# A 1-core decoder layer on Trainium2: output bias moved from TensorE to GpSimd, row transposition and V earlier on TensorE, ScalarE's copies reordered

## The edit

The output bias of both attention parts was a second, bf16 matmul accumulated onto the projection. Now GpSimd adds it in place to the residual input (x0 or x1) of each unit, once that unit's normed rows have been made, and VectorE's residual addition waits for it. The bias rows kept for TensorE shrink from 384 to 128 columns; the output biases are loaded over all lanes by a broadcast DMA. On TensorE the transposition of unit r+2's rows (with the context's) goes ahead of the scores of unit r, and V of unit r+1 goes from the end of the step to ahead of the projection. ScalarE copies the transposed rows first in a step, and V right behind the copy of ot.

```diff
--- before.py
+++ after.py
@@ -102,11 +102,12 @@
 
 
         TERMS, LANES = 3, 32
-        brow = sb("brow", [P, 3 * DIM])
+        brow = sb("brow", [P, DIM])
+        out_bias = sb("out_bias", [P, 2 * DIM])
         pick_of = sb("pick_of", [P, 4])
-        bhigh = sb("bhigh", [P, 3 * DIM], BF16)
-        brest = sb("brest", [P, 2, 3 * DIM])
-        bias_rows = sb("bias_rows", [P, 3 * DIM], BF16)
+        bhigh = sb("bhigh", [P, DIM], BF16)
+        brest = sb("brest", [P, 2, DIM])
+        bias_rows = sb("bias_rows", [P, DIM], BF16)
         bias_pick = sb("bias_pick", [P, BANK], BF16)
 
 
@@ -260,6 +261,7 @@
         s_ctx = [sem(f"s_ctx{n}") for n in range(2)]
         s_set, s_pset, s_cast, s_tri, s_bq = sem("s_set"), sem("s_pset"), sem("s_cast"), sem("s_tri"), sem("s_bq")
         s_pick = sem("s_pick")
+        s_out_bias, s_biased = sem("s_out_bias"), sem("s_biased")
         s_keys, s_spread, s_blank = [sem(f"s_keys{n}") for n in range(2)], [sem(f"s_spread{n}") for n in range(2)], sem("s_blank")
         s_stats, s_aggr, s_var, s_rstd, s_xn = (sem(f"s_{n}") for n in ("stats", "aggr", "var", "rstd", "xn"))
         s_xt, s_xtc, s_qkv, s_v, s_qk, s_rope, s_ropeq = (sem(f"s_{n}") for n in ("xt", "xtc", "qkv", "v", "qk", "rope", "ropeq"))
@@ -586,6 +588,19 @@
                     for half in range(2):
                         last = nc.tensor.transpose(bank(TAIL, half * P, (half + 1) * P), ot[:, half * P:(half + 1) * P], ident)
                     last.then_inc(s_o, 1)
+                if 0 <= r + 2 < UNITS:
+                    pe.wait_ge(s_xn, u + 3)
+                    wait(pe, s_vbd, u * 2 + 2)
+                    last = nc.tensor.transpose(bank(FRONT, 0, P), xn[:, par, :], ident)
+                    if r + 3 == PAIRS:
+                        pe.wait_ge(s_wx, 16 * 2)
+                    if in_b(r + 3):
+                        n = u + 3 - PAIRS
+                        pe.wait_ge(s_ctx[n % 2], n // 2 * 32 + 32)
+                        last = nc.tensor.transpose(bank(FRONT, P, 2 * P), context[:, n % 2, :], ident)
+                    last.then_inc(s_xt, 1)
+                    if r < 0:
+                        keep_busy(2, ROUTER)
                 if 0 <= r < UNITS:
                     both_scores(par)
                 if 0 <= r - 2 < UNITS:
@@ -621,28 +636,24 @@
                         last = nc.tensor.matmul(bank(ROUTER, n * EXPERTS, (n + 1) * EXPERTS), x3t[:, n * P:(n + 1) * P],
                                                 gate_w, start=True, stop=True)
                     last.then_inc(r_lg, 1)
-                if 0 <= r + 2 < UNITS:
-                    pe.wait_ge(s_xn, u + 3)
-                    wait(pe, s_vbd, u * 2 + 2)
-                    last = nc.tensor.transpose(bank(FRONT, 0, P), xn[:, par, :], ident)
-                    if r + 3 == PAIRS:
-                        pe.wait_ge(s_wx, 16 * 2)
-                    if in_b(r + 3):
-                        n = u + 3 - PAIRS
-                        pe.wait_ge(s_ctx[n % 2], n // 2 * 32 + 32)
-                        last = nc.tensor.transpose(bank(FRONT, P, 2 * P), context[:, n % 2, :], ident)
-                    last.then_inc(s_xt, 1)
-                    if r < 0:
-                        keep_busy(2, ROUTER)
+                if 0 <= r + 1 < UNITS:
+                    src, wv = (xt[:, 1 - par, :], wqkv[:, 2 * DIM:3 * DIM]) if in_a(r + 1) else (xt[:, in_ctx(u + 1), :], wx[:, 4, :])
+                    half_d = DIM // 2
+                    if r + 2 < UNITS:
+                        pe.wait_ge(s_xtc, u + 3)
+                        pe.wait_ge(s_set, 10)
+                    for b in range(2):
+                        at = FRONT * BANK + 2 * P + b * half_d
+                        for h in range(2):
+                            last = nc.tensor.matmul(ps[SPAD * h:SPAD * (h + 1), at:at + half_d], src[:, SPAD * b:SPAD * (b + 1)],
+                                                    wv[:, half_d * h:half_d * (h + 1)], start=True, stop=True)
+                    last.then_inc(s_v, 1)
                 if 0 <= r - 2 < UNITS:
-                    if r == 2:
-                        pe.wait_ge(s_bias_rows, 3)
                     fill(r)
                     pe.wait_ge(s_ytc, u - 1)
                     a = 0 if in_a(r - 2) else 1
                     to = bank(TAIL, 3 * P, 4 * P)
-                    nc.tensor.matmul(to, yt[:], wx[:, 5, :] if a else wproj, start=True, stop=False)
-                    nc.tensor.matmul(to, onesb[:], bias_rows[:, (1 + a) * DIM:(2 + a) * DIM], start=False, stop=True).then_inc(s_op, 1)
+                    nc.tensor.matmul(to, yt[:], wx[:, 5, :] if a else wproj, start=True, stop=True).then_inc(s_op, 1)
                 if 0 <= r - 1 < UNITS:
                     pe.wait_ge(s_pt, u * 2)
                     pe.wait_ge(s_vbd, u * 2)
@@ -669,21 +680,13 @@
                     if len(blocks):
                         if r + 3 == PAIRS:
                             pe.wait_ge(s_pick, 1)
+                            pe.wait_ge(s_bias_rows, 3)
                         lanes = slice(blocks[0] * P, (blocks[-1] + 1) * P)
                         nc.tensor.matmul(bank(QKV, lanes.start, lanes.stop), bias_rows[:, 0:DIM], bias_pick[:, lanes], start=True, stop=False, skip_group_check=True)
                         for n in blocks:
                             last = nc.tensor.matmul(real(bank(QKV, n * P, (n + 1) * P)), wx[:, n, :], real(xt[:, par if n < 2 else in_ctx(u + 3), :]),
                                                     start=False, stop=True, skip_group_check=True)
                     last.then_inc(s_qkv, 1)
-                if 0 <= r + 1 < UNITS:
-                    src, wv = (xt[:, 1 - par, :], wqkv[:, 2 * DIM:3 * DIM]) if in_a(r + 1) else (xt[:, in_ctx(u + 1), :], wx[:, 4, :])
-                    half_d = DIM // 2
-                    for b in range(2):
-                        at = FRONT * BANK + 2 * P + b * half_d
-                        for h in range(2):
-                            last = nc.tensor.matmul(ps[SPAD * h:SPAD * (h + 1), at:at + half_d], src[:, SPAD * b:SPAD * (b + 1)],
-                                                    wv[:, half_d * h:half_d * (h + 1)], start=True, stop=True)
-                    last.then_inc(s_v, 1)
                 if -2 <= r < 0:
                     keep_busy(3, ROUTER)
                 if 0 <= r < UNITS:
@@ -753,8 +756,8 @@
             act.dma_start(w_self[:], io["w_self"]).then_inc(s_wself, 16)
             act.wait_ge(s_set, 10)
             for n in range(TERMS):
-                act.dma_start(brow[LANES * n:LANES * n + 4, 0:DIM], io["biases"][:, 2 * DIM:].rearrange("o (m d) -> (o m) d", d=DIM)).then_inc(s_bias, 16)
-                act.dma_start(brow[LANES * n:LANES * n + 1, DIM:], io["biases"][:, 0:2 * DIM]).then_inc(s_bias, 16)
+                act.dma_start(brow[LANES * n:LANES * n + 4, :], io["biases"][:, 2 * DIM:].rearrange("o (m d) -> (o m) d", d=DIM)).then_inc(s_bias, 16)
+            act.dma_start(out_bias[:], io["biases"][:, 0:2 * DIM].partition_broadcast(P)).then_inc(s_out_bias, 16)
             act.wait_ge(s_wself, 16)
             nc.scalar.mul(bq_scaled[:], cols[:, 0:1], HD ** -0.5).then_inc(s_bq, 1)
 
@@ -770,14 +773,6 @@
 
             def step(u, r):
                 par = r % 2
-                if 0 <= r - 2 < UNITS:
-                    act.wait_ge(s_yt, u - 1)
-                    wait(act, s_op, u - 2)
-
-                    v_bias = cols[:, 2:3] if in_a(r - 2) else cols[:, 3:4]
-                    nc.scalar.activation(yt[:], bank(TAIL, 2 * P, 3 * P), ACT.Identity, bias=v_bias).then_inc(s_ytc, 1)
-                if 0 <= r - 1 < UNITS:
-                    keep_probs(u - 1, 1)
                 if 0 <= r + 2 < UNITS:
                     act.wait_ge(s_xt, u + 3)
                     wait(act, s_v, u + 1)
@@ -786,12 +781,27 @@
                         nc.scalar.copy(to, bank(FRONT, 0, 2 * P).rearrange("p (n t) -> p n t", n=2)).then_inc(s_xtc, 1)
                     else:
                         nc.scalar.copy(xt[:, par, :], bank(FRONT, 0, P)).then_inc(s_xtc, 1)
+                if 0 <= r - 2 < UNITS:
+                    act.wait_ge(s_yt, u - 1)
+                    wait(act, s_op, u - 2)
+
+                    v_bias = cols[:, 2:3] if in_a(r - 2) else cols[:, 3:4]
+                    nc.scalar.activation(yt[:], bank(TAIL, 2 * P, 3 * P), ACT.Identity, bias=v_bias).then_inc(s_ytc, 1)
+                if 0 <= r - 1 < UNITS:
+                    keep_probs(u - 1, 1)
                 if 0 <= r < UNITS:
                     exp_half(u, 0)
                 if 0 <= r - 1 < UNITS:
                     act.wait_ge(s_pv, u)
                     wait(act, s_o, u - 1)
                     nc.scalar.copy(ot[:], bank(OT_BANK, 0, 2 * P)).then_inc(s_otc, 1)
+                if 0 <= r + 1 < UNITS:
+                    if r + 1 == 0:
+                        act.wait_ge(s_pset, 7)
+                    act.wait_ge(s_v, u + 2)
+                    wait(act, s_pv, u)
```

(25 more changed lines are left out.)

## What the kernel has to compute

```python
def _layernorm(x, axis=-1, eps=1e-05):
    m = jnp.mean(x, axis=axis, keepdims=True)
    v = jnp.var(x, axis=axis, keepdims=True)
    return (x - m) / jnp.sqrt(v + eps)

# self attention: 16 heads of 8, causal
qkv = x @ W_attn + b_attn
att = jnp.where(causal, (q @ k.T) / np.sqrt(8), -jnp.inf)
y = softmax(att) @ v
return y @ W_proj + b_proj                     # output bias 1

# cross attention: rope on q and k, each row sees the last 64 positions up to its own
q = apply_rope(query @ q_w.T + q_b) * d ** -0.5
k = apply_rope(key @ k_w.T + k_b); v = value @ v_w.T + v_b
return (softmax(windowed(q @ k.T)) @ v) @ o_w.T + o_b   # output bias 2

# experts: top 2 of 8, 128 -> 512 -> 128 with exact gelu
logits = flat @ gate_w + gate_b
topv, topi = lax.top_k(logits, 2); topw = softmax(topv)
final = sum over experts of (gelu(flat @ W1e + b1e) @ W2e + b2e) * routing[:, e]

x = x + self_attention(_layernorm(x))
x = x + cross_attention(_layernorm(x), ctx)
x = x + experts(_layernorm(x))
```

## Baseline

| | |
|---|---|
| time, median of 3 runs | 295.13 us (294.18 to 295.31) |
| time of the profiled execution | 293.89 us |
| span of the profiled execution | 292.2 us |
| busy: TensorE / its weight load | 85% / 67% |
| busy: VectorE | 70% |
| busy: ScalarE | 62% |
| busy: GpSimd | 54% |
| granted TensorE clock, mean | 0.97 |
| one step in self attention, scores to scores (from 71.11 to 76.02 us) | 4.91 us |
| two steps with the router (first mask matmul at 125.70, 132.44 and 138.01 us) | 6.74 and 5.57 us |
| bias matmul L645, first and last of 32 | 24.3 and 194.3 us |

### One profiled run, no edit

How to read it: one execution, slowest core, us unless ns; L and a number is a source line. 1 busy time by engine, 2 the same in 40 slices (tenths; PEclk the granted TensorE clock), 3 DMA queues, 4 the chain that set the end, 5 groups by cost and what they waited for, 6 DMA issues and landing times. The chain is left out here.

```text
span 292.2 us, 10292 instructions
## 1 busy us (share of the span) xinstructions
PE 247.6 (85%) x3184; PEld 196.9 (67%) x3200; DVE 204.1 (70%) x775; ACT 182.3 (62%) x532; POOL 156.6 (54%) x193
## 2 busy tenths in 40 slices
PE   5979999999999999999898987757999999999000
PEld 5756766666766767766576764646998999999000
DVE  5477877777777778898898977766896466664061
ACT  2368787878776666858667586545565666666000
POOL 7688644444453133137584564564687655455261
PEclk9999999999999999999999999999999999999755
DMA  6996300000004453332533332012233222220292
GB/s 156 271 345 187 130 1 0 0 0 0 10 16 112 134 151 87 99 81 91 159 108 100 98 98 82 24 50 69 65 97 107 79 67 64 64 63 28 63 254 63
DMA packets 26140, 26.84 MB, mean 92 GB/s; under 512 B 7585, under 2 KB 19541, under 8 KB 26100
## 3 DMA queue, kind: packets, MB, share of 16 engines
q1 hardware_dynamic: 22166, 20.71, 25.4%
q0 software_dynamic: 2304, 3.98, 3.9%
q10 hardware_dynamic: 1630, 1.65, 2.0%
HBM read 19.27 MB, written 7.78 MB: 93 GB/s over the span
## 5 line engine op out<-in xcount | busy, mean ns | idle before, releaser
L1179 POOL DMA_INDIRECT expert_slots<-rows,slot x32 | 32.1, 1004 | 29.2 <-DVE slot L1024 18.6
L1301 POOL DMA_INDIRECT expert_out<-outrow,dest x35 | 34.8, 994 | 22.8 <-DVE weight L1135 14.4
L764 ACT ACTIVATE probs<-shifted 128x448 f32<-128x448 f32 x64 | 36.9, 577 | 15.7 <-DVE shifted L879 15.1
L562 PE MATMUL ps<-early,probs 128*128 128x128 f32 x256 | 40.5, 281 | 2.5 <-ACT probs L764 2.1
L874 DVE TENSOR_REDUCE top<-ps 128x16 f32<-128x896 f32 x32 | 34.9, 1090 | 8.6 <-PE ps L554 8.4
L879 DVE TENSOR_TENSOR shifted<-ps,top 128x448 f32<-128x448 f32 x64 | 39.4, 618 | 2.0 <-DVE top L874 0.2
L848 ACT ACTIVATE hidt<-ps,w_now 128x128 f32<-128x128 f32 x140 | 40.1, 376 | 0.1
L769 ACT COPY pt<-ps 128x512 f32<-128x512 f32 x64 | 37.4, 585 | 3.9 <-PE ps L562 0.8
L726 PE MATMUL ps<-xgt,w_now 128*128 128x128 f32 x280 | 38.0, 279 | 0.7 <-ACT xgt L842 0.4
L1255 POOL TENSOR_TENSOR rstd<-vareps,neghalf 128x1 f32<-128x1 f32 x32 | 17.8, 556 | 37.9 <-DVE vareps L936 36.8
L744 PE MATMUL ps<-w,hidt 128*128 x280 | 37.5, 277 | 0.0
(11 more groups left out here) (181 smaller groups left out, 521.0 us busy)
## 6 DMA issues: line engine op xcount, KB each, us to landing
kbd<-key_blocks SPq DMA_DIRECT2D x16, 448.0 KB, 3.4
w<-in_w SPq DMA_DIRECT2D x1, 2048.0 KB, 9.3
later_rows<-expert_slots SPq DMA_DIRECT2D x25, 65.0 KB, 1.8
context<-in_ctx SPq DMA_DIRECT2D x32, 28.0 KB
key_blocks<-y SPq DMA_DIRECT2D x2, 448.0 KB, 2.9
key_blocks<-qkt SPq DMA_DIRECT2D x32, 28.0 KB
y<-expert_out SPq DMA_DIRECT2D x4, 224.0 KB
y<-expert_out ACTq DMA_DIRECT2D x4, 224.0 KB
```

The costliest lines, as they stand in the source:

```text
L562: last = nc.tensor.transpose(bank(PT_BANK, m * P, (m + 1) * P), probs[:, h, 2 * m:2 * m + 2, :].rearrange("p h k -> p (h k)"), ident)
L764: nc.scalar.activation(probs[:, h, :, 0:SEQ], shifted[:, h, :, :], ACT.Exp).then_inc(s_exp, 1)
L1179: nc.gpsimd.indirect_dma_start(slots, bass.IndirectOffsetOnAxis(ap=slot[:, ring, 2 * n + rank:2 * n + rank + 1], axis=0), rows[:, ring, n, ...
L1301: nc.gpsimd.indirect_dma_start(ybuf, bass.IndirectOffsetOnAxis(ap=dest[:, n:n + 1], axis=0), outrow[:, n, :], None, bounds_check=2 * YROWS ...
```

## On the chip

Run time went up by 1.3%.

| | before | changed |
|---|---|---|
| time, median | 295.22 us (294.18 to 296.33, 4 runs) | 299.66 us (297.22 to 300.12, 4 runs) |
| ratio | | 1.0133, 95% interval 1.0067 to 1.0199 |
| span of the profiled execution | 292.2 us | 298.0 us |
| mean granted TensorE clock | 0.97 | 0.943 |

The change makes the kernel slower, by 1.3%. Timed again beside the experiments the changed kernel took 299.77 us against 296.08 us: ratio 1.015 (1.0103 to 1.0198). A ratio is given with its interval as the timed executions gave it; it is not the quotient of the two medians, and differs from it by up to 0.4%.

What follows compares the result with a forecast made beforehand. TensorE and ScalarE were taken to bound the self-attention half, VectorE the router steps. The terms -1.7 - 0.4 + 1.5 gave -0.6 us, with perhaps a little more from TensorE's smaller load: 294.0 us, range 290.0 to 297.0.

Steps and rivals of the forecast that it cites:

- Self-attention loop: Self-attention half: V moved into TensorE's wait, row transposition ahead of the scores; 0.1 us gained a step, 1.7 over 16.
- the four cross steps ahead of the router: Cross-attention steps before the router starts: the new order may give 0.4 us more.
- GpSimd's additions fit into its idle time: GpSimd's 32 bias additions, 0.45 us each, were to fit into its idle time.
- Router steps: Cross attention with the router: transpositions between the rows' transposes and the scores cost 0.3 us, five times, 1.5 us lost.
- V, once moved, shortens nothing there: Router steps, where VectorE sets the pace: moving V away was to gain nothing.
- the prediction's way to the slower side: Transpositions delay all 14 router steps by 0.3 us (+4.2 us), first half's gain is lost: 299 us; chance of slower 0.23.

Runs made afterwards that it cites:

- the bias part alone: Changed kernel with TensorE and ScalarE back in the order of the kernel before, GpSimd still adding the output bias: 297.11 us against 296.67, ratio 1.0003.
- the order alone: Changed kernel with the bias matmul back on TensorE and no additions on GpSimd, new TensorE and ScalarE order kept: 298.16 us against 296.67, ratio 1.0049.
- small memsets: Changed kernel with GpSimd's two memsets of y cut into eight of a quarter the size, six moved to steps 12 to 17: 298.93 us, ratio 1.0104.

## Afterwards

### Why the prediction was wrong

The prediction was next to no change, 294.0 us against 295.13 with a range of 290.0 to 297.0; the kernel took 299.66 us against 295.22, and 299.77 against 296.08 beside the experiments. The main cause of the loss is the new order of TensorE and ScalarE in the steps that also carry the router (from step 20 on). With the old order put back on TensorE and ScalarE in those steps alone, the kernel took 296.89 us against 296.67 for the kernel before, ratio 0.9998, and the stretch from unit 20's to unit 30's scores fell from 63.0 to 60.7 us (60.5 before), and the step from 30 to 31 from 7.7 to 6.6 us (6.5 before).

- **Self-attention loop, 1.7 us gained, and 0.4 us in the four cross steps ahead of the router.** Right in sum, wrong in its split, so the sum is luck. It was argued from a loop of two steps between the scores and ScalarE's copy of the transposed probabilities. From unit 4's to unit 20's scores the change gained 1.75 us (82.30 to 80.55): 0.7 to 0.9 us up to unit 16 and 1.0 us in the four steps behind it, and 0.4 us more ahead of unit 3. It is the order's gain: with the bias part alone this stretch took 82.65 us, with the order alone 80.96. Why the steps behind unit 16 gain 0.26 us each, and not 0.1, was not taken apart.
- **GpSimd's additions fit into its idle time.** Right for the additions by themselves: they took 0.45 us each, and with the bias part alone the ratio was 1.0003 (0.9972 to 1.0033) and units 20 to 30 took 0.2 us more.
- **Router steps, 1.5 us lost, by the transpositions ahead of the scores.** This step failed. The loss from unit 20 to 30 was 2.5 us, and the reason was only half of it. The transpositions do lengthen VectorE's wait for the scores, from 0.22 to 0.44 us in four of the five steps concerned and by 0.11 us in the fifth: 1.0 us, not 1.5. But the prediction said that V, once moved, shortens nothing there, and put at nothing what it lengthens. V now stands ahead of the output projection, whose end VectorE's residual addition needs, and VectorE sets the pace there. The projection used to end at 135.17 us, 0.22 us before VectorE had finished its first subtraction; in the changed kernel it ends 0.03 us behind it, and the addition starts 0.20 us later after that subtraction, five times: 1.0 us more. The other 0.5 us are not assigned. With the transpositions put back and V left early, the find-max waited 0.22 us again, the addition waited 0.30 us for the projection, and units 20 to 30 took 62.9 us: nothing was won. The transpositions had gone back between V and the projection. No run put V back alone, so how the two share the loss is read from the traces and not shown by a run of its own. That the prediction's way to the slower side named 299 us is luck as well: it had all 14 router steps lose 0.3 us and the first half gain nothing.
- **Left out: the early steps.** The step from unit 3 to 4 grew by 1.3 us. A GpSimd memset of 1.8 us stretches VectorE's norming of the next rows from 0.34 to 2.11 us. It did so in the kernel before (1.50 us), where the rows were needed almost a step later; with the bias part alone it took 2.10 us and cost only 0.3 us. Moving the transposition ahead of the scores spent that slack: TensorE waited 1.27 us. With the memset cut up, the norming took 0.41 us and the step 4.64 us.
- **Left out: the last attention step.** From unit 30's to 31's scores it takes 6.53 us before and 7.68 after. About 0.45 us of the 1.15 are the clock's: from the rows' transposes to the scores it took 1.05 us at the low clock and 0.59 before. With small memsets, where the clock stayed at 1.00, the step took 7.21 us; with the order alone 6.92 and with the bias part alone 6.64, both at 1.00. So 0.7 us are the change's, 0.4 of them the order's alone. No run took this step apart any further.

Added up: -0.4 + 1.3 - 1.75 + 2.5 + 1.15 = +2.8 us by unit 31, of 3.2 to 3.3 us in the spans at like clocks. The low clock between 180 and 210 us, which looked like the main cause in the first pair of traces, is not: a second trace of the kernel before has it too (0.66 to 0.75 in that stretch). It is a smaller part: beside the experiments the changed kernel's executions had a median clock of 0.941 against 0.955, and at like clocks the times differ by about 3 us where the medians differ by 3.7. Why its clock is low more often was not shown.

What stays open: the order part alone timed at 1.0049 and the bias part alone at 1.0003, together at 1.013 to 1.015. The intervals of the order alone (1.0012 to 1.0085) and of the whole change (1.0103 to 1.0198) do not meet, so the two parts together cost more than each by itself would add up to. Up to unit 30's scores the trace of the order alone and that of the whole change agree within 0.3 us; by unit 31's they are 0.5 to 0.8 us apart, 0.45 of it the clock's. The median clock was 0.954 with the order alone and 0.941 with both. Behind unit 31 the clock's falls, different in every trace, hide what is left.

### What to carry to other kernels

Before you move work ahead of something on an engine that is full, list the consumers of everything that it will now stand in front of, and check each against the engine that sets the pace of each stage; the order that pays in one stage can cost in the next, and here the better kernel changes its order where the router starts. An operation that is moved to an earlier place also spends the slack that hid its producer's slow cases, so look for the longest instance of the producer, not its mean. And take two traces of the kernel before: one execution whose clock stays at 1.00 can make the next kernel's look like a regression of the clock.

### What the runs showed of the hardware

- A norming of 128x128 on VectorE, 0.34 us alone, took 2.11 us beside a 128x2048 memset on GpSimd, and ended 0.08 us after it; beside a memset of a quarter of the size it took 0.41 us.
- The granted clock of the same program differs between executions: in one trace 1.00 from 180 to 210 us, in the other 0.66, 0.74 and 0.75 in the three windows of 10 us (a mean of stretches at 1.2 and at 2.4 GHz). In the second it fell to 0.50 (1.2 GHz) at 181.2 us. In the 4 us ahead of that TensorE was busy for 2.33 us, and for 2.31 us in the same stretch of the trace without a fall. The span grew by 2.5 us.
- The transposes of the router's rows and of the attention output, start to the next scores, took 0.59 us at a clock of 1.00, and 1.04 and 1.05 us where the clock was at 0.50.
